# Reading the row numbers of an edge counter from TensorE's result memory, and counting and making the position table in one block

**Profile.** How to read it: one execution, slowest core, us unless ns; L and a number is a source line. 1 busy time by engine, 2 the same in 40 slices (tenths; PEclk the granted TensorE clock), 3 DMA queues, 4 the chain that set the end, 5 groups by cost and what they waited for, 6 DMA issues and landing times. The chain is left out here.

```text
span 3664.6 us, 57250 instructions
## 1 busy us (share of the span) xinstructions
PE 2524.5 (69%) x14623; PEld 1906.6 (52%) x14623; DVE 2608.4 (71%) x7782; ACT 2013.0 (55%) x5963; POOL 2089.0 (57%) x1978
## 2 busy tenths in 40 slices
PE   5337772899757767789487778867767757777531
PEld 2113331566445555567366666655556757776430
DVE  8449982444489799999466577888868758878542
ACT  0013330577512588889466677678867748765110
POOL 8747773776100233334477577577547767720776
PEclk9769995899889898899799899978779979978555
DMA  2335555887379544432466577678668969944321
GB/s 71 87 98 150 156 149 103 254 248 241 103 250 314 170 143 149 143 103 86 131 199 207 184 240 239 212 243 246 211 216 268 274 218 285 279 130 116 89 88 45
DMA packets 521868, 653.93 MB, mean 178 GB/s; under 512 B 99208, under 2 KB 292294, under 8 KB 521544
## 3 DMA queue, kind: packets, MB, share of 16 engines
q1 hardware_dynamic: 455688, 549.38, 48.0%
q0 software_dynamic: 65856, 100.90, 10.3%
HBM read 436.87 MB, written 241.92 MB: 185 GB/s over the span
## 5 line engine op out<-in xcount | busy, mean ns | idle before, releaser
L1628 POOL DMA_INDIRECT look<-table_d,ids x196 | 195.3, 996 | 604.4 <-DVEq L1604 565.6
L1953 POOL DMA_INDIRECT xg_c<-r_d,src_row x392 | 412.1, 1051 | 168.6 <-issue 115.5
L2711 POOL DMA_INDIRECT out<-x_f,out_row x196 | 202.2, 1032 | 176.7 <-DVE x_f L2777 118.0
L1953 POOL DMA_INDIRECT xg_c<-x1d_d,src_row x196 | 217.2, 1108 | 104.8 <-issue 59.4
L1953 POOL DMA_INDIRECT xg_c<-x2d_d,src_row x196 | 198.4, 1012 | 114.5 <-issue 59.4
L933 POOL DMA_INDIRECT xd<-in_x,ids x196 | 215.8, 1101 | 73.3 <-issue 51.4
L1953 POOL DMA_INDIRECT xg_c<-g1d_d,src_row x196 | 206.4, 1053 | 79.5 <-issue 59.4
L557 POOL DMA_INDIRECT rows_d<-row,slot_i x196 | 198.4, 1012 | 67.0 <-issue 57.7
L2067 ACT ACTIVATE term_c<-xg_c,scale 128x128 f32<-128x128 f32 x392 | 125.2, 392 | 179.0 <-DMA xg_c<-x1d_d,src_row 107.7
L1972 DVE TENSOR_TENSOR_SCAN agg_t_c<-flags_c,agg_t_c,term_t_c 128x512 f32<-128x512 bf16 x96 | 122.9, 1280 | 102.9 <-ACT term_t_c L2051 55.5
L334 POOL DMA_INDIRECT xs<-in_x_vec,node_i x132 | 167.4, 1268 | 41.4 <-issue 41.4
(11 more groups left out here) (481 smaller groups left out, 8903.7 us busy)
## 6 DMA issues: line engine op xcount, KB each, us to landing
flags_c<-cont_d SPq DMA_DIRECT2D x245, 128.0 KB
xm<-rows_d SPq DMA_DIRECT2D x49, 512.0 KB
m_d<-m_c SPq DMA_DIRECT2D x98, 256.0 KB, 4.3
r_d<-r_c SPq DMA_DIRECT2D x98, 256.0 KB
m_in_c<-m_d SPq DMA_DIRECT2D x98, 256.0 KB
e_c<-rows_d SPq DMA_DIRECT2D x98, 256.0 KB
x_f<-in_x SPq DMA_DIRECT2D x67, 256.0 KB
out<-x_f SPq DMA_DIRECT2D x67, 256.0 KB
```

The source lines that it names most:

```text
L1628: pool.indirect_dma_start(out=look[:, t, :], out_offset=None, in_=table_d[:, :], in_offset=bass.IndirectOffsetOnAxis(ap=ids[:, 0, t:t + 1] ...
L1953: pool.indirect_dma_start(out=xg[:, s, k, :], out_offset=None, in_=table, in_offset=bass.IndirectOffsetOnAxis(ap=src_row[:, t:t + 1], axis=0),
L2711: pool.indirect_dma_start(out=out[:, :], out_offset=bass.IndirectOffsetOnAxis(ap=out_row[:, t:t + 1], axis=0), in_=x4[:, n % SF, k, :], in ...
```

**Old kernel.**

| | before |
|---|---|
| time, median of 3 runs (lowest to highest) | 3661.57 us (3656.16 to 3665.37) |
| the profiled execution: its own time, its span | 3667.19 us, 3664.6 us |
| busy over the span: PE, DVE, ACT, POOL | 69%, 71%, 55%, 57% |
| DMA moved, mean | 653.93 MB, 178 GB/s |
| slice of the span, in 40 | 91.6 us |

**Computes.**

```python
N, E, D = 50000, 25000, 128
x: (50000, 128), node_vec: (50000,), src, dst: (25000,), edge_attr_128: (25000, 128)
# in each layer, h[src] is read and messages are summed by dst:
msg = (h[src] + e) @ W1.T
deg = jax.ops.segment_sum(jnp.ones(src.shape[0], h.dtype), dst, num_segments=n)
agg = jax.ops.segment_sum(msg, dst, num_segments=n)
```

**Patch.** The row of numbers `lanes` is no longer kept in SBUF in the order in which it is compared. GpSimd makes it as columns, TensorE transposes them once into a 2-byte tile of its result memory (PSUM), `lanes_ps`, and every comparison of the helper `equal` reads that tile. The position table is made at the end of the counting block, with four PSUM banks of its own, and is stored from ScalarE's queue, while the gathers of that block may still run. The clearing of `row` moves from the start of the third block to VectorE's program between the comparisons and the counts of the first; the third block's SyncE and GpSimd no longer wait for it.

```diff
-            lanes_i = sb("lanes_i", [P, WIDE], I32, st)
-            lanes = sb("lanes", [P, WIDE], BF16, st)
+            lanes_i = sb("lanes_i", [P, 4, P], I32, st)
+            lanes = sb("lanes", [P, 4, P], BF16, st)
+            lanes_ps = bank(st, "lanes_ps", BF16)
...
             def equal(dve, to, width, s, t):
...
-                row = lanes[:, 0:width].rearrange("p (h two) -> p h two", two=2).unsqueeze(1).to_broadcast([P, K, width // 2, 2])
+                row = lanes_ps[:, 0:width].rearrange("p (h two) -> p h two", two=2).unsqueeze(1).to_broadcast([P, K, width // 2, 2])
                 return dve.tensor_tensor(to.rearrange("p k (h two) -> p k h two", two=2), row, same, ALU.is_equal)
...
+                @block.scalar
+                def _(act):
+                    act.wait_ge(results.sem, results.at(1))
+                    for c, w in CH:
+                        act.dma_start(table_d[c * P * P:(c * P + w) * P, :].rearrange("(p l) f -> p (l f)", l=P),
+                                     tab[0:w, c, :, :].rearrange("p l f -> p (l f)")).then_inc(once_out.sem, 16)
+                    act.wait_ge(once_out.sem, once_out.at(4))
...
-                    pool.iota(lanes_i[:, :], pattern=[[1, WIDE]], base=-MID, channel_multiplier=0).then_inc(steps_g.one(), 1)
+                    pool.iota(lanes_i[:, :, :], pattern=[[P, 4], [0, P]], base=-MID, channel_multiplier=1).then_inc(steps_g.one(), 1)
...
+                    dve.wait_ge(lanes_turned.sem, lanes_turned.at(1))
                     for g in range(GROUPS):
...
                     dve.wait_ge(hot_used.sem, hot_used.at(TILES))
+                    dve.memset(row[:, :, :, :], 0.0).then_inc(steps_v.one(), 1)
                     for s in range(2):
-                        dve.tensor_copy(count[:, s, :], c_ps[s][:, 0:HI]).then_inc(steps_v.one(), 1)
-                    settled(dve)
+                        dve.tensor_copy(count[:, s, :], c_ps[s][:, 0:HI]).then_inc(counted.sem, 1)
+                    dve.wait_ge(counted.sem, counted.at(2))
+                    dve.wait_ge(turned.sem, turned.at(1))
+                    dve.tensor_copy(total[:, :], tot_ps[:, 0:HI]).then_inc(steps_v.one(), 1)
...
                 @block.tensor
                 def _(pe):
+                    pe.wait_ge(lanes_ready.sem, lanes_ready.at(1))
+                    for c in range(4):
+                        w = min(P, WIDE - c * P)
+                        mm = pe.transpose(lanes_ps[:, c * P:c * P + w], lanes[0:w, c, :], ident_b[0:w, 0:w])
+                    mm.then_inc(lanes_turned.sem, 1)
                     for t in range(TILES):
...
+                    pe.wait_ge(counted.sem, counted.at(1))
                     pe.matmul(tot_ps[:, 0:HI], ones[:, :], count[:, 0, :], start=True, stop=True)
...
                 @block.sync
                 def _(sp):
-                    sp.wait_ge(consts.sem, consts.at(1))
                     for g in range(GROUPS):
...
                 @block.gpsimd
                 def _(pool):
-                    pool.wait_ge(consts.sem, consts.at(1))
...
                 @block.vector
                 def _(dve):
-                    dve.memset(row[:, :, :, :], 0.0).then_inc(steps_v.one(), 1)
-                    settled(dve)
-                    dve.sem_inc(consts.sem, 1)
-
                     def hot(t):
```

More of the change, by code:

```diff
@@ L278, in graph_kernel @@
             BX = 6
+            BUF = 5
+            row = sb("row", [P, BUF, K, ROW], F32, st)
             EARLY = [g for g in range(GROUPS) if g % 3 != 2]
@@ L282, in graph_kernel @@
             hot_used = signal("hot_used")
+            counted, lanes_ready, lanes_turned = signal("counted"), signal("lanes_ready"), signal("lanes_turned")
             xs0_in = [signal(f"xs0_in{s}", 16, "pool_queue") for s in range(BX)]
@@ L298, in edge_parts @@
                 return [part(0, P, 0, REST), part(0, EVEN_P, REST, TILES), part(EVEN_P, FULL_P, REST, TILES)]
+            total = sb("total", [P, HI], F32, st)
+            upto_hi = sb("upto_hi", [P, HI], F32, st)
+            ones_hi = sb("ones_hi", [P, HI], F32, st)
+            last = sb("last", [P, HI], F32, st)
+            split_i = sb("split_i", [P, 2, HI], I32, st)
+            split_f = sb("split_f", [P, 2, HI], F32, st)
+            tail = sb("tail", [P, HI], F32, st)
+            has = sb("has", [P, HI], F32, st)
+            tab = sb("tab", [P, 4, P, 2], F32, st)
+            CH = [(c, min(P, HI - c * P)) for c in range(4)]
             ps = ExitStack()
@@ L303, in graph_kernel @@
                 c_ps = [bank(ps, f"c_ps{s}") for s in range(2)]
+                tot_ps = bank(ps, "tot_ps")
+                pre_ps = bank(ps, "pre_ps")
+                tr_ps = [bank(ps, f"tr_ps{s}") for s in range(2)]
                 @block.sync
@@ L345, in _ @@
                     dve.memset(e2[:, :, :], 0.0).then_inc(steps_v.one(), 1)
+                    dve.memset(ones_hi[:, :], 1.0).then_inc(steps_v.one(), 1)
                     settled(dve)
@@ L355, in _ @@
                     dve.wait_ge(steps_g.sem, lanes_made)
-                    dve.tensor_copy(lanes[:, :], lanes_i[:, :]).then_inc(steps_v.one(), 1)
+                    dve.tensor_copy(lanes[:, :, :], lanes_i[:, :, :]).then_inc(lanes_ready.sem, 1)
                     dve.tensor_copy(lane[:, :], lane_i[:, :]).then_inc(steps_v.one(), 1)
@@ L472, in _ @@
                     dve.sem_inc(results.sem, 1)
-            for s, n in ((once_out, 4), (turned, 3), (turned_out, 1), (results, 1)):
+                @block.tensor
+                def _(pe):
+                    pe.wait_ge(lanes_ready.sem, lanes_ready.at(1))
[3 more added lines that the diff above has]
+                    mm.then_inc(lanes_turned.sem, 1)
+                    for t in range(TILES):
+                        for s, low in ((0, low_of[:, t, :]), (1, hot_lo[:, t % 8, :])):
+                            pe.wait_ge(hot_ready.sem, hot_ready.at(2 * (t // K) + s + 1))
+                            mm = pe.matmul(c_ps[s][:, 0:HI], low, hot_hi[:, s, t % 8, 0:HI],
+                                           start=(t == 0), stop=(t == TILES - 1))
+                        mm.then_inc(hot_used.sem, 1)
+                    pe.wait_ge(counted.sem, counted.at(1))
+                    pe.matmul(tot_ps[:, 0:HI], ones[:, :], count[:, 0, :], start=True, stop=True)
+                    pe.matmul(pre_ps[:, 0:HI], above[:, :], count[:, 0, :], start=True, stop=True).then_inc(turned.sem, 1)
+                    pe.wait_ge(counted.sem, counted.at(2))
+                    for c, w in CH:
+                        mm = pe.transpose(tr_ps[1][0:w, chunk(c)], count[:, 1, c * P:c * P + w], ident[:, :])
+                    mm.then_inc(turned.sem, 1)
+                    pe.wait_ge(turned_out.sem, turned_out.at(1))
+                    for c, w in CH:
+                        mm = pe.transpose(tr_ps[0][0:w, chunk(c)], tail[:, c * P:c * P + w], ident[:, :])
+                    mm.then_inc(turned.sem, 1)
+            for s, n in ((consts, 1), (once_in, 6), (src_in, 3), (dst_in, 3), (hot_ready, 2 * GROUPS), (hot_used, TILES),
+                         (once_out, 4), (turned, 3), (turned_out, 1), (results, 1)):
                 s.spent(n)
-            BUF = 5
-            row = sb("row", [P, BUF, K, ROW], F32, st)
+            retire([(counted, 2), (lanes_ready, 1), (lanes_turned, 1)])
+            for h in range(BX):
+                retire([(xs0_in[h], K * len(range(h, len(EARLY), BX))), (xs0_out[h], len(range(h, len(EARLY), BX)))])
             lo_t = sb("lo_t", [P, 3, P], F32, st)
@@ L665, in _ @@
                         act.copy(lo_t[:, t % 3, :], t_ps[t % 2][:, 0:P]).then_inc(lo_ready.sem, 1)
-            consts.spent(1)
             turned.spent(1)
```

**Estimate beforehand.** The prediction took GpSimd to bound the counting block. Freed gathers (31 us), table block and clearing off the path (23 us) and the third block (2 us) sum to 56 us: 3605 us, range 3590 to 3645.

**Outcome.** New time over old: 0.9848, so faster.

| | before | after |
|---|---|---|
| median (lowest to highest), us | 3659.98 (3656.16 to 3665.37) | 3605.97 (3600.87 to 3606.60) |
| ratio of after to before, with its 95% interval | | 0.9848 (0.9831 to 0.9865) |
| the profiled execution: its own time, its span, us | 3667.19, 3664.6 | 3606.04, 3604.0 |
| busy over the span: PE, DVE, ACT, POOL | 69%, 71%, 55%, 57% | 70%, 72%, 56%, 57% |
| last gather of the counting block begins, us | 214.4 | 180.3 |

The ratio is 1.5% less time; at 3660 us it means 56 us, and its interval 49 to 62 us. The medians lie 54 us apart. The two profiled executions stand 60.6 us apart in span, and the four milestones say where: 34.1 us in the gathers of the counting block, 22.5 us more up to the first gather of the place block, 4.7 us more inside the place block.

What follows compares the result with a forecast made beforehand.

Steps and rivals of the forecast that it cites:

- What bounds the block: Counting block: GpSimd's gathers and last store end it; DVE, done near 135 us, adds some 25 us and stays ahead.
- The freed gathers: Counting block: 132 gathers fall from 1.268 to about 1.0 us, 35 us, less 4 us, so 31 us.
- The full term: Counting block: 132 gathers x 0.268 us gives 35 us, before anything is held back.
- the 4 us held back: Counting block: 4 us of the 35 left to the table's two-input DVE operations, which now run beside the gathers.
- The reason for the freed gathers: Counting block: slow gathers seem held until a comparison ends; comparisons reading one tensor from PSUM would free them, 31 us.
- What the trace before already had: DVE operations with two SBUF inputs can lock GpSimd out; it claimed no run so far shows the one-input form.
- the main step: Counting block: reading one comparison operand from PSUM stops DVE from holding GpSimd's gathers, 31 us.
- The table and the clearing: Between counting block and third block's first gather: table block and clearing of `row` leave the path, 23 us.
- The place block: Third block: GpSimd scatters already run near the unhindered pace, so only 2 us added.
- The rival that did not come: Comparisons lose double rate on PSUM: 1.79 us each, third block some 40 us longer, about 3720 us; slower overall 0.10.
- The size: Whole kernel: 56 us gained, 3605 us; chance of faster by over 0.3% 0.85.

**Why the prediction was right.**

The main cause of the measured gain is that the 132 gathers of the counting block (the first large one, in which VectorE, or DVE, compares and TensorE counts) no longer wait for DVE's comparisons, since these read one operand from PSUM instead of both from SBUF: a gather fell from 1268 to 1006 ns, and the last one begins 34.1 us sooner. With the row in PSUM alone, in the old order of blocks, the kernel took 3622.86 us against 3663.14, a ratio of 0.9886 (0.9869 to 0.9902). The second cause is that the making of the position table and the clearing of `row` no longer stand between that block and the place block, the one that computes the place of each edge and scatters the rows: with the table and the clearing moved, but the row of numbers in SBUF, the kernel took 3648.49 us against the same 3663.14, a ratio of 0.9949 (0.9930 to 0.9968). The whole change took 3605.97 us, a ratio of 0.9848 (0.9831 to 0.9865).

- **What bounds the block.** It was forecast that GpSimd's gathers and the store behind them end the counting block, and that DVE stays ahead of them even with the table and the clearing added. That held: in the changed kernel DVE's last copy for the table ends at 156.4 us and the last gather at 181.3 us.
- **The freed gathers.** The forecast was 35 us, less 4 us for the table's arithmetic beside them. They gave 34.1 us. The full term was right; the 4 us held back were too much, since only two gathers beside that arithmetic took longer, by 0.4 us together.
- **The reason for the freed gathers.** The forecast took it that a gather is held until a comparison has ended and that one operand in PSUM would change that. It was inferred from rows of one kernel; the runs show it for the comparisons. Copying the row back into SBUF, with all else as changed, brings the 1.25 and 1.80 us back. With values twice as wide, and comparisons of 1.78 to 1.79 us, gathers take 1.00 us when the row is in PSUM and 2.00 us when it is in SBUF. The Trainium skill (SBUF — State Buffer, SBUF: two separate sides) names DVE operations with two SBUF inputs as holders of a port pair that GpSimd shares, for the whole instruction, against a GpSimd operation that reads SBUF. The traces agree for the comparisons: with both inputs in SBUF they held gathers at either rate, with the row in PSUM at neither.
- **What the trace before already had.** The forecast said that no run so far showed the form with only one input in SBUF. For another operation the place block of the kernel before has it: a scatter that began 0.02 us behind the start of one with its first input in PSUM and its second in SBUF (the custom one of L591) took 0.98 us, its free pace, and was over 0.44 us after that operation had ended, where scatters held by a comparison were over 0.85 to 0.88 us after it. So there was a row to support the main step, which was only inferred.

```profile
342.34 0.56 DVE L591 CUSTOM_DVE_ANT_0 junk<-a_ps,hot_hi 128x391 f32<-128x391 f32 x1
342.36 0.98 POOL L557 DMA_INDIRECT rows_d<-row,slot_i  x1 [0.30 <-issue]
```

- **The table and the clearing.** The forecast was 23 us. From the last gather to the place block's first it was 28.8 us before and 6.3 us after: 22.5 us. No run moved the table or the clearing alone; in the trace before, the table block lasted 16.75 us, and the rest is the stretch with the clearing.
- **The place block.** The forecast added 2 us, as its scatters seemed near their free pace. This is the term that was mis-sized: the block became 4.7 us shorter, and 6.5 us with the row in PSUM alone (344.9 us against 351.4). Its own 49 comparisons held scatters and gathers as well, 29 of them in the kernel before, which then took up to 1.72 us each; with the change the means of both fell from 1012 and 1057 ns to 990 and 1015 ns.
- **The rival that did not come.** The strongest way to end slower was that the comparison would lose on PSUM the double rate that it has with 2-byte values in SBUF: 1.79 us each instead of 0.97, and about 3720 us. With 2-byte values in PSUM it takes 963 ns, so the rate holds. With 4-byte values in PSUM it was 1776 ns and 3705.23 us, in one execution. So the rival was real, and its price some 15 us too high: the place block became 18 us longer than before (369.5 us against 351.4) where some 40 had been put down. Without the 2-byte row the change would have been slower than the kernel before. The Trainium skill (VectorE: DVE Perf Modes, Why PSUM operands drop a tier) allows the double rate with a PSUM operand and not for 4-byte values; the trace agrees at 963 and 1776 ns.
- **The size.** The forecast was 56 us, and the ratio gives 56 us (49 to 62). The two profiled executions differ by more, 60.6 us, as the one before was itself 7 us above its median. In them the gathers gave 3 us more than was forecast and the place block 3 us more, so that the total met the forecast to the microsecond is partly luck.

**What to carry to other kernels.**

When indirect DMAs of GpSimd bound a stage and VectorE works beside them, compare the duration of one while VectorE runs with the duration once it is done: a longer one that ends at a fixed distance behind a VectorE instruction (0.87 us here) is held by it. Here, putting one of the two operands in PSUM freed GpSimd, and at 2 bytes it cost VectorE no time: 963 ns for a comparison instead of 970. And once such a stage is bounded by GpSimd, serial work of the other engines that needs only their own results can be moved from the next block into it.

**What the runs showed of the hardware.**

A gather that is held is held only around its start, and then for what is left of the instruction that DVE is running. In the three kernels with the row in SBUF (the one before, and those with the row copied back as 2-byte and as 4-byte values) a gather of the counting block ended 0.85 to 0.88 us after the end of that instruction, whether this was a comparison of 0.42, of 0.97 or of 1.79 us; the next comparison, which ran beside the rest of the gather, did not hold it again. So gathers fall into step with the comparisons: two in 3.66 us, which is three pairs of 1.22 us, and with 4-byte values one in 2.30 us, which is one pair. The timeline of the changed kernel in the table's arithmetic, DVE and POOL, shows the same with another instruction.

```profile
147.35 1.00 POOL L359 DMA_INDIRECT xs<-in_x_vec,node_i  x1 [0.30 <-issue]
147.37 0.58 DVE L413 TENSOR_TENSOR start<-upto_hi,total 128x391 f32<-128x391 f32 x1
...
148.58 0.57 DVE L418 SCALAR_TENSOR_TENSOR last<-start,count 128x391 f32<-128x391 f32 x1
148.66 1.36 POOL L359 DMA_INDIRECT xs<-in_x_vec,node_i  x1 [0.31 <-issue]
```

The gather that began 0.02 us ahead of L413 took 1.00 us. The one that began 0.08 us behind L418 ended at 150.02, 0.87 us after L418 had ended. So an instruction of 0.57 us can add at most about 0.44 us to a gather that takes 1.00 us anyway (an estimate: 0.57 and 0.87, less 1.00). This is part of why some 20 us of clearing and table arithmetic cost the gathers only 0.4 us. Three of the gathers began beside the clearing of `row`, an instruction of 4.46 us without an input, and took 1.00 us each.

Two inputs in SBUF are not the only case. The same kernel, ahead of its comparisons, shows a gather beside an operation with one SBUF tile as input and another as output:

```profile
14.96 0.98 DVE L391 TENSOR_SCALAR part<-part_f 128x1568 bf16<-128x1568 f32 x1
15.35 1.46 POOL L359 DMA_INDIRECT xs<-in_x_vec,node_i  x1 [0.30 <-issue]
```

It ended at 16.81 us, again 0.87 us behind the operation. Of the two gathers that were held in the table's arithmetic, the second (1.03 us) began beside such an operation too, a CAST. So to move one of two operands is enough for the comparisons here, and not a rule for every operation of VectorE.
